# Product keys: the output product as three fp16 passes, GpSimd making the low half, the tables converted during the first attention

## The chip, the cores and the metric

One core of a Trainium2 chip runs the whole program. The metric is the device time of one execution in microseconds (us). Engines are named as in the profile: PE is TensorE (PEld its weight loads), DVE is VectorE, ACT is ScalarE, POOL is GpSimd, SP is SyncE, which here only issues DMAs.

## The reference, cut to what matters

The input x is 4 x 1024 tokens of 256 values. Four layers are added to it one after the other: an attention to a context of 77 rows, a layer of product-key experts, a second attention (rotary positions, a mask), and a layer of eight routed experts. The change is in the second of them:

```python
xn = _rmsnorm(x, norm_w)
q = (xn @ w_q.T).reshape(b, t, H, 2, DK)
sim1 = jnp.einsum('bthd,hkd->bthk', q[..., 0, :], keys[:, :, 0, :])
sim2 = jnp.einsum('bthd,hkd->bthk', q[..., 1, :], keys[:, :, 1, :])
s1, i1 = jax.lax.top_k(sim1, K)
s2, i2 = jax.lax.top_k(sim2, K)
...
fs, pk = jax.lax.top_k(all_sc, K)
fi = jnp.take_along_axis(all_idx, pk, axis=-1)
wd = expert_down[fi]
wu = expert_up[fi]
hidden = jax.nn.gelu(jnp.einsum('btd,bthkd->bthk', xn, wd), approximate=False)
hidden = hidden * jax.nn.relu(fs)
return jnp.einsum('bthk,bthkd->btd', hidden, wu)
```

There are 8 heads, 8 chosen experts for each, and 4096 experts in all, with two tables of 4096 x 256 (`expert_down`, `expert_up`).

## The kernel before

Four stages follow one another, each a block of programs for the five engines, and all engines meet between two blocks: `attention` "a0" (0 to 300 us of the span), `product_key_experts` (to 1484), `attention` "a1" (to about 1840) and `routed_experts`.

**Product keys.** No expert is gathered. For a pair of token tiles (256 tokens, 16 pairs) PE computes the product with all 4096 rows of `expert_down`, ACT takes the gelu, each hidden value is multiplied by its weight (zero unless the expert was chosen), and PE multiplies by all of `expert_up`. The first product and the similarities are each three fp16 passes (high by high, low by high, high by low), on tables that were scaled and split into two fp16 halves at the start of the stage (L958 to L967, L1126 to L1144 on DVE; L938 to L941 on ACT; the fold of query weights and keys on PE, L761 to L768). The output product (`outputs`, L828) is a plain fp32 product, 64 matmuls of 128x256 in a pair, each shown as two records.

A round `step(m)` runs as follows. On PE, for k = 0 to 7: the weights of two blocks of 8 tokens (`weights`, from the one-hot matrices `rows` and `cols`), two groups of the next pair's first product (`hidden`), a quarter of its similarities; then `turn` and `outputs(m)`. At matmul 52 of the 64, `outputs` calls `selections(m + 1)`, which waits for DVE's `sel_ready`. On DVE: `expand` (three tensor_tensor forms, L1063 to L1071, that build the one-hot matrices for one k, one k ahead), `weigh` (L1081, hidden times weight, in place in fp32); after k = 7 `winners(m + 1)`, the long chain of maxima and indices that ends in `sel_ready` (L1047), then `split`, `norm`, and `expand(m + 1, 0)`, for which the next round's first weights wait. ACT does the gelu (L917) and copies out of PSUM. POOL does nothing in this stage. Two rounds are one turn of a hardware loop.

**Attention.** One routine for both. PE, ACT and DVE run steps -3 to 32 for 32 tiles: step i holds the scores of tile i + 1, the weighted values of tile i, and on DVE the `normalise` of tile i + 3 (L523, needs the DMA of `xa`), the sum with the residual of tile i - 1 (L574, needs the DMA of `xr`). SP issues constants, the `xr` loads, the spread of the values (L229), then a list `also` (L259) of loads for the next stage, and only then the stores and further `xr` loads. The `xa` loads (with the mask rows in a1) are issued by POOL. In a0 `also` holds the query weights, keys, norm weights and `expert_down`; in a1 it holds the blank rows of `slots_d` (4160 KB) and ten tables of the routed layer.

Of the kernel before, what the change touches and what calls it, by code (L numbers as in the profile page):

```python
# [34 lines left out]
E8, CAP = 8, N // 8  # L35

# [63 lines left out]
def attention(nc, tag, x_in, x_out, mv, ctxT, wqT, wkT, wvT, woT, bmask, ident_d, rope=None, mask=None,  # L100
              identb_d=None, keep=None, also=(), fresh=False):
# [11 lines left out]
    with ExitStack() as ctx:  # L113
# [33 lines left out]
        if fresh:  # L147
            x_all, st_all = sb("x_all", [P, TILES, D]), sb("st_all", [P, TILES, 6])
        if rope:
# [50 lines left out]
        def steps(eng, step):  # L200
# [7 lines left out]
            with eng.Fori(FIRST // 2, (LAST + 1) // 2) as t:  # L208
                for c in range(2):
                    step(t * 2 + c, t, c)  # L210
# [28 lines left out]
        def _(sp):  # L239
# [14 lines left out]

            for p in range(2):
# [5 lines left out]
            with sp.Fori(0, TILES // 2 - 1) as t:  # L261
# [4 lines left out]
            for p in range(2):  # L266
                store(TILES - 2 + p, p)
# [4 lines left out]
        def _(pool):  # L272
            pool.memset(vals_bd[:], 0.0).then_inc(zeroed, 1)

            def load(i, p):
                pool.dma_start(xa[:, p, :], x_in[i]).then_inc(xa_loaded[p], 16)
                if mask is not None:
                    pool.dma_start(mi[:, p, :], mask[i]).then_inc(xa_loaded[p], 16)

            for p in range(2):  # L280
                load(p, p)
            spread_values(pool, pieces[CUT:], spread_too)
            with pool.Fori(0, TILES // 2 - 1) as t:
                for p in range(2):
                    i = t * 2 + p
                    pool.wait_ge(y_ready, i + 1)
                    pool.nop(nofuse=True)
                    if mask is not None:
                        pool.wait_ge(mask_ready, i + 1)
                        pool.nop(nofuse=True)  # L290
                    load(i + 2, p)

        @block.tensor
        def _(pe):
# [114 lines left out]
            steps(pe, step)  # L409

        @block.scalar
        def _(act):
# [39 lines left out]
            steps(act, step)  # L452

        @block.vector
        def _(dve):
# [140 lines left out]
            steps(dve, step)  # L596
# [10 lines left out]
TB = 8  # L607


class ProductKeys:  # L610


    def __init__(self, nc, ctx):
        NS = 2 * PH

        self.hid = ctx.enter_context(nc.sbuf_tensor("pb_hid", [P, 2, NF, 2 * P], F32))
        self.nw = ctx.enter_context(nc.sbuf_tensor("pb_nw", [P, DC], F32))
        self.wq = self.hid[:, 0, 0:NS, :]
        self.kT = self.hid[:, 0, NS:NS + NS * NKEYS // (2 * P), :].rearrange("p a (b k) -> p (a b) k", k=NKEYS)
        self.raw = self.hid[:, 1].rearrange("p f t -> p (f t)").rearrange("p (c n) -> p c n", c=DC)  # L620
        self.keys_loaded = ctx.enter_context(nc.semaphore("pb_keys_loaded"))
        self.down_loaded = ctx.enter_context(nc.semaphore("pb_down_loaded"))

    def loads(self, a):

        return [(self.wq, a["w_q"], self.keys_loaded), (self.kT, a["keysT"], self.keys_loaded),
                (self.nw[:], a["norm_w"], self.keys_loaded),
                (self.raw, a["down"].rearrange("p c f r -> p c (f r)"), self.down_loaded)]


def product_key_experts(nc, x_in, x_out, mv, pk, up_d, ident_d, identh_d, iota8_d, iota_d):
# [12 lines left out]
    with ExitStack() as ctx:  # L644
# [6 lines left out]
        def ps(name, shape, dt=F32):  # L651
# [21 lines left out]
        to_fit = sb("to_fit", [P, DC])
# [12 lines left out]
        hit = sb("hit", [P, 2, HS, TOPK, TOPK], BF16)  # L686
# [4 lines left out]
        w_unit = sb("w_unit", [P, 2, 2])  # L691
# [13 lines left out]
        consts, up_loaded = sem("consts"), sem("up_loaded")  # L705
        limit, most_ready, fit_ready, hi_ready, down_split, x_split = (sem(n) for n in (
            "limit", "most_ready", "fit_ready", "hi_ready", "down_split", "x_split"))
        fit_step = sem("fit_step")
        fold_ready, fold_copied, fold_split = sem("fold_ready"), sem("fold_copied"), sem("fold_split")
# [10 lines left out]

        def pair_of(ap, m):
            return ap[bass.ds(m * 2, 2)].rearrange("q p d -> p q d")

        @block.sync
        def _(sp):
# [3 lines left out]
            sp.dma_start(up[:], up_d).then_inc(up_loaded, 16)  # L729
# [30 lines left out]
        def _(pe):  # L760
            pe.wait_ge(pk.keys_loaded, 48)  # L761
            for c in range(DC):
                if c:
# [818 lines left out]
```

## Time and profile before

| | us |
|---|---|
| median of 3 runs | 2004.37 (2002.62 to 2007.88) |
| the profiled execution | 2007.74 |
| its span in the trace | 2005.9 |
| PE busy | 1803.1 (90%) |
| DVE busy | 1518.4 (76%) |
| ACT busy | 528.7 (26%) |
| POOL busy | 137.6 (7%) |
| attention a0, product keys (from, to) | 0 to 300.3, 300.3 to 1484 |

Matmuls are pipelined, so a busy PE says little by itself. What is to be read is which wait ends last at the places where one engine hands over to another.

### The profile page before, as it was taken

The numbers are of one execution on the slowest core, as the hardware profiler recorded it, in microseconds if no ns is written. First come the engines' busy times: TensorE is split into PE (matmuls) and PEld (weight loads), VectorE is DVE, ScalarE is ACT, GpSimd is POOL, SyncE is SP. The second block draws the span as 40 slices with busy tenths as digits, with TensorE's granted clock in tenths as the row PEclk, the third lists the DMA queues.
The fourth block names the chain that finished last, engine by engine and source line by source line (L and its number), as shares of the span: only waits on it lengthen the run. The fifth ranks groups of instructions, "written<-read, shape, count | busy, mean of one in ns | idle before, by whom it ended". The sixth has DMA issues, their size and how long they took to land. (4 is left out here: it accounts for less than half of the span.)

```text
span 2005.9 us, 39931 instructions
## 1 busy us (share of the span) xinstructions
PE 1803.1 (90%) x13836; PEld 1553.0 (77%) x13836; DVE 1518.4 (76%) x5071; ACT 528.7 (26%) x916; POOL 137.6 (7%) x182
## 2 busy tenths in 40 slices
PE   3999986899999999999999999999776499998676
PEld 2888874788888888888888888888655388887644
DVE  5677767988898898888888888988834378885433
ACT  1444434312212211221222122112002144443121
POOL 2000000000000000000000000000021011110534
PEclk7999996999999999999999999999988699998588
DMA  8111112000000000000000000000027711110131
GB/s 274 45 52 47 52 38 108 7 2 17 17 1 18 17 1 18 17 17 2 17 17 2 17 17 18 1 12 12 11 60 71 165 52 52 49 52 22 67 106 53
DMA packets 64525, 81.37 MB, mean 41 GB/s; under 512 B 15835, under 2 KB 57765, under 8 KB 63606
## 3 DMA queue, kind: packets, MB, share of 16 engines
q1 hardware_dynamic: 52502, 58.27, 11.1%
q0 software_dynamic: 7712, 16.88, 2.8%
q10 hardware_dynamic: 4160, 4.19, 0.7%
q8 instruction: 96, 1.57, 0.3%
q14 instruction: 55, 0.45, 0.1%
HBM read 59.05 MB, written 25.30 MB: 42 GB/s over the span
## 5 line engine op out<-in xcount | busy, mean ns | idle before, releaser
L834 PE MATMUL pe_ps_o<-pe_up,pb_hid 128*128 128x256 f32 x2048 | 449.7, 381 | 1.9 <-DVE pb_hid L1081 1.9
L834 PEld LDWEIGHTS pe_ps_o<-pe_up,pb_hid 128*128 128x128 f32 x2048 | 388.0, 191 | 54.0 <-DVE pb_hid L1081 2.1
L917 ACT ACTIVATE pb_hid<-pe_ps_h,pe_back 128x512 f32<-128x512 f32 x256 | 175.8, 687 | 500.8 <-PE pe_ps_h L809 500.8
L824 PEld LDWEIGHTS pe_ps_w<-pe_cols,pe_rows 128*128 128x128 f16 x4096 | 242.1, 124 | 54.7 <-issue 15.0
L809 PE MATMUL pe_ps_h<-pe_x_hi,pe_down_hi 128*128 128x256 f16 x1024 | 282.6, 276 | 1.1 <-ACT pb_hid L917 1.1
L809 PE MATMUL pe_ps_h<-pe_x_lo,pe_down_hi 128*128 128x256 f16 x1024 | 279.2, 273 | 0.0
L809 PE MATMUL pe_ps_h<-pe_x_hi,pe_down_lo 128*128 128x256 f16 x1024 | 279.1, 273 | 0.0
L824 PE MATMUL pe_ps_w<-pe_cols,pe_rows 128*128 128x64 f16 x4096 | 253.6, 248 | 25.1 <-DVE pe_cols L1070 12.9
L1081 DVE TENSOR_TENSOR pb_hid<-pb_hid,pe_ps_w 128x512 f32<-128x512 f32 x256 | 172.2, 684 | 73.1 <-PE pe_ps_w L824 72.7
L354 PEld LDWEIGHTS a_ps_v<-a_vals_bd,a_pT 128*128 128x128 f32 x1280 | 187.4, 192 | 31.3 <-issue 3.3
L354 PE MATMUL a_ps_v<-a_vals_bd,a_pT 128*128 (+1 forms) x1280 | 192.4, 282 | 0.2
L330 PE MATMUL a_ps_s<-a_keys_bd,a_qT 128*128 (+1 forms) x512 | 179.6, 433 | 3.1 <-DVE a_pr L541 2.7
L539 DVE TENSOR_REDUCE a_mx<-a_ps_s 128x4 f32<-128x308 f32 x256 | 121.4, 474 | 77.6 <-PE a_ps_s L330 75.9
L1070 DVE TENSOR_TENSOR pe_cols<-pe_eq,pe_selT 128x1024 f16<-128x1024 f16 x256 | 164.4, 682 | 0.0
L430 ACT ACTIVATE a_pr<-a_pr 128x616 f32<-128x616 f32 x128 | 91.8, 717 | 257.2 <-DVE a_pr L541 257.2
L1065 DVE TENSOR_TENSOR pe_rows<-pe_selT,pe_iota 128x2048 f16<-128x2048 f16 x128 | 155.8, 1217 | 0.0
L541 DVE TENSOR_TENSOR a_pr<-a_ps_s,a_mx 128x308 f32<-128x308 f32 x256 | 122.4, 478 | 8.8
L809 PEld LDWEIGHTS pe_ps_h<-pe_x_hi,pe_down_hi 128*128 128x128 f16 x1024 | 103.5, 101 | 11.6 <-ACT pb_hid L917 1.4
L809 PEld LDWEIGHTS pe_ps_h<-pe_x_lo,pe_down_hi 128*128 128x128 f16 x1024 | 103.5, 101 | 10.2
L809 PEld LDWEIGHTS pe_ps_h<-pe_x_hi,pe_down_lo 128*128 128x128 f16 x1024 | 100.2, 98 | 11.7
L425 ACT ACTIVATE a_pT<-a_ps_t 128x384 f32<-128x384 f32 (+1 forms) x256 | 102.4, 426 | 21.4 <-PE a_ps_t L340 21.3
L924 ACT ACTIVATE pe_selT<-pe_ps_t 128x1024 f16<-128x1024 f16 x16 | 16.4, 1023 | 329.3 <-PE pe_ps_t L846 329.3
(210 smaller groups left out, 2378.2 us busy)
## 6 DMA issues: line engine op xcount, KB each, us to landing
slots_d<-in_blank SPq DMA_DIRECT2D x1, 4160.0 KB, 69.8
re_taken<-slots_d SPq DMA_DIRECT2D x8, 520.0 KB, 7.1
a_x_all<-in_x ACTq DMA_DIRECT2D x4, 1024.0 KB, 14.5
a_xr<-in_x SPq DMA_DIRECT2D x32, 128.0 KB, 2.1
a_xa<-in_x POOLq DMA_DIRECT2D x32, 128.0 KB, 2.3
pb_hid<-in_down SPq DMA_DIRECT2D x1, 4096.0 KB, 18.6
x<-a_xo SPq DMA_DIRECT2D x32, 128.0 KB, 1.7
pe_x<-x SPq DMA_DIRECT2D x16, 256.0 KB, 3.0
```

Of the source, the lines that this page charges most:

```text
L330: pe.matmul(bank, qT[:, p, k // 2, :], keys_bd[:, k // 2, j // TPB, (k % 2) * GRP:(k % 2 + 1) * GRP, :], start=(mask is None), stop=True). ...
L354: last = pe.matmul(ps_v[:, u * VW:(u + 1) * VW], pT[:, k % 2, c - GROUPS[k % 2], :], vals_bd[:, i // TPB, u * UC + c, :], start=(c == 0), ...
L425: act.activation(pT[:, k % 2, 0:n], ps_t[:, k % 2, 0:n], ACT.Copy).then_inc(pT_copied, 1)
L539: dve.tensor_reduce(mx[:, p, k], s, AX.X, ALU.max).then_inc(max_ready, 1)
L541: dve.tensor_tensor(to, s, mx[:, p, k].unsqueeze(2).broadcast_to([P, GRP, SK]), ALU.subtract).then_inc(sub_ready, 1)
L809: last = pe.matmul(ps_h[:, g % 2, j, :], w_part[:, c, f, :], x_part[:, p, c, :], start=(c == 0 and n == 0), stop=(c == DC - 1 and n == 2))
L824: last = pe.matmul(ps_w[:, g % 2, :, t], rows[:, buf, at, :], cols[:, buf, k, at, :], start=(k == 0), stop=(k == PARTS - 1))
L834: last = pe.matmul(ps_o[:, q, :], hid[:, p, f, q * P:(q + 1) * P], up[:, f, :], start=(f == 0), stop=(f == NF - 1))
L917: act.activation(hid[:, p, 2 * g:2 * g + 2, :], ps_h[:, g % 2], ACT.Gelu, scale=back[:, 0:1]).then_inc(hid_ready, 1)
L1065: dve.tensor_tensor(rows[:, buf].rearrange("p t (a b) -> p t a b", b=2), selT[:, 0, at].unsqueeze(2).broadcast_to(wide), iota[:].unsqueeze ...
L1070: last = dve.tensor_tensor(cols[:, buf, part].rearrange("p t (a b) -> p t a b", b=2), halves, selT[:, 2 + part, at].unsqueeze(2).broadcast ...
L1081: dve.tensor_tensor(v, v, ps_w[:, g % 2].rearrange("p (q f) t -> p q f t", q=2), ALU.mult).then_inc(weighted, 1)
```

## The change

- `outputs` takes two fp16 halves of the weighted hidden values and of `expert_up`: 192 fp16 matmuls of 128x256 in a pair in place of 64 fp32 ones. The halves lie interleaved in the bytes of the fp32 hidden value, so each weight load reads every second fp16 number.
- DVE's `weigh` writes the product to one of four small buffers (`product`); ACT copies it to the high half (`upper`), POOL subtracts and writes the low half (`lower`). PE's `outputs` waits for all 16 low halves, DVE's `weigh` for the low half of four blocks ago.
- The tables are no longer prepared at the start of the product keys. POOL loads both during a0, DVE finds their largest values in eight pieces after steps 4 to 11 (`part_peaks`), PE folds query weights and keys before step 12, POOL reduces across partitions, scales and splits everything in pieces of 512 columns (`convert`).
- In both attentions the `xa` (and mask) loads move from POOL's queue to SP's. Those of tiles 2 to 5 are issued behind `also`, later ones follow in the order store(i), `xr` of tile i + 2, `xa` of tile i + 6.
- Smaller: `hit` shares bytes with `grid`, one more [128, 2] operation in `winners`, the column index of `cols` is laid out as 2 x column + half.

```diff
-        def steps(eng, step):
+        def steps(eng, step, between=None, during=None):
...
+            cuts = (FIRST // 2, (LAST + 1) // 2) if prep is None else (FIRST // 2, PEAKS, FOLD, FIT, (LAST + 1) // 2)
+            for a, b in zip(cuts, cuts[1:]):
+                if between and a > FIRST // 2:
+                    between(a)
+                with eng.Fori(a, b) as t:
+                    for c in range(2):
+                        step(t * 2 + c, t, c)
+                        if during and a == PEAKS:
+                            during(t, c)
...
+            def reload(i, p):
+                sp.wait_ge(y_ready, i - 1)
+                sp.nop(nofuse=True)
+                if mask is not None:
+                    sp.wait_ge(mask_ready, i - 1)
+                    sp.nop(nofuse=True)
+                load(i, p)
+
+            for p in range(2):
+                load(p, p)
             for p in range(2):
                 sp.sem_inc(stored[p], 16)
                 sp.dma_start(xr[:, p, :], x_in[p]).then_inc(xr_loaded[p], 16)
             spread_values(sp, pieces[:CUT], spread)
             for dst, src, done in also:
                 sp.dma_start(dst, src).then_inc(done, 16)
-            with sp.Fori(0, TILES // 2 - 1) as t:
+            for i in range(2, 6):
+                reload(i, i % 2)
+            with sp.Fori(0, TILES // 2 - 3) as t:
                 for p in range(2):
                     i = t * 2 + p
                     store(i, p)
                     sp.dma_start(xr[:, p, :], x_in[i + 2]).then_inc(xr_loaded[p], 16)
+                    reload(i + 6, p)
...
             spread_values(pool, pieces[CUT:], spread_too)
-            with pool.Fori(0, TILES // 2 - 1) as t:
...
+            if prep is not None:
+                pool.wait_ge(fresh_sums, TILES)
+                prep.load(pool)
+                prep.convert(pool)
...
+                if a == FOLD:
+                    pe.wait_ge(q_copied, 2 * FOLD + 2)
+                    pe.wait_ge(res_done, 2 * FOLD - 1)
+                    prep.fold_keys(pe, (ps_q[:].rearrange("p a c t -> p (a c t)"), ps_w[:]))
...
+    def part_peaks(self, dve, j):
+
+        dve.wait_ge(self.raw_loaded, 32)
+        width = DC * NF * P // TB
+        for k in range(2):
+            last = dve.tensor_reduce(self.parts[:, k, bass.ds(j, 1)], self.raw[k][:, bass.ds(j * width, width)],
+                                     AX.X, ALU.max, apply_absolute_value=True)
+        last.then_inc(self.parts_done, 1)
+
+    def fold_keys(self, pe, banks):
+
+        pe.wait_ge(self.keys_loaded, 48)
+        for n in range(4):
+            c, g = divmod(n, 2)
+            if n >= 2:
+                pe.wait_ge(self.fold_copied, n - 1)
+            for s in range(PH):
+                last = pe.matmul(banks[n % 2][:, s * NKEYS:(s + 1) * NKEYS], self.wq[:, g * PH + s, c * P:(c + 1) * P],
+                                 self.kT[:, g * PH + s, :], start=True, stop=True)
+            last.then_inc(self.fold_made, 1)
+        pe.wait_ge(self.fold_copied, 4)
...
+    def convert(self, pool):
...
+        pool.wait_ge(self.peaks_ready, 5)
+        for k in range(2):
+            load_chunk(k)
+        pool.partition_all_reduce(self.most[:], self.peaks[:], P, bass.bass_isa.ReduceOp.max).then_inc(self.most_ready, 1)
+        pool.wait_ge(self.most_ready, 1)
+        pool.tensor_scalar(self.unit[:], self.most[:], 1e-30, 1.0 / DS, ALU.max, ALU.mult).then_inc(self.most_ready, 1)
+        pool.wait_ge(self.fit_ready, 2)
...
+            for n in range(0, CHUNK, PIECE):
+                to, piece = slice(at + n, at + n + PIECE), src[:, n:n + PIECE]
+                pool.tensor_scalar(dst[:, 0, to], piece, scale, None, ALU.mult).then_inc(self.hi_made, 1)
+                pool.tensor_scalar(piece, piece, scale, None, ALU.mult).then_inc(self.hi_made, 1)
+                done += 1
+                pool.wait_ge(self.hi_made, 2 * done)
+                pool.tensor_tensor(dst[:, 1, to], piece, dst[:, 0, to], ALU.subtract).then_inc(self.lo_made, 1)
...
             def outputs(m, p, between=None):
-                pe.wait_ge(weighted, (m + 1) * NB)
+                pe.wait_ge(lo_ready, (m + 1) * NB)
...
-                        last = pe.matmul(ps_o[:, q, :], hid[:, p, f, q * P:(q + 1) * P], up[:, f, :],
-                                         start=(f == 0), stop=(f == NF - 1))
+                        for n, (h, u_part) in enumerate(((0, up_hi), (1, up_hi), (0, up_lo))):
+                            last = pe.matmul(ps_o[:, q, :], halves[:, p, f, q * P:(q + 1) * P, h], u_part[:, f, :],
+                                             start=(f == 0 and n == 0), stop=(f == NF - 1 and n == 2))
...
+            def upper(m, p, g):
+
+                act.wait_ge(weighted, m * NB + g + 1)
+                act.activation(block_of(p, g, 0), product[:, g % NT], ACT.Copy).then_inc(hi_ready, 1)
+
             def step(m, p, turns=True):
                 for g in range(HG):
                     gelu(m + 1, 1 - p, g)
+                    if g:
+                        upper(m, p, g - 1)
                     if g == HG // 2 - 1:
                         similarities(m + 1, 0)
+                upper(m, p, HG - 1)
                 similarities(m + 1, 1)
...
+            def lower(m, p, g):
+
+                pool.wait_ge(hi_ready, m * NB + g + 1)
+                pool.tensor_tensor(block_of(p, g, 1), product[:, g % NT], block_of(p, g, 0), ALU.subtract).then_inc(lo_ready, 1)
...
                     dve.wait_ge(w_ready, m * NB + g + 1)
-                    v = hid[:, p].rearrange("p f (q t) -> p q f t", q=2)[:, :, :, g * TB:(g + 1) * TB]
-                    dve.tensor_tensor(v, v, ps_w[:, g % 2].rearrange("p (q f) t -> p q f t", q=2),
-                                      ALU.mult).then_inc(weighted, 1)
+                    if not (isinstance(m, int) and m == 0 and g < NT):
+                        dve.wait_ge(lo_ready, m * NB + g - (NT - 1))
+                    v = hid[:, p].rearrange("p f (q t) -> p (f q) t", q=2)[:, :, g * TB:(g + 1) * TB]
+                    dve.scalar_tensor_tensor(product[:, g % NT], v, shrink[:], ps_w[:, g % 2],
+                                             ALU.mult, ALU.mult).then_inc(weighted, 1)
```

## Rows read from the trace of the kernel before

**Rows 1.** Busy time by stretch: from:to, length, each engine's busy us (instructions), PE clock, DMA

```profile
120.00:160.00 40.00, 40.00 (x279) 35.42 (x278) 29.13 (x77) 17.52 (x40) 2.69 (x5) 1.00 0.16 49
722.40:762.80 40.40, 40.40 (x474) 35.44 (x472) 35.38 (x70) 11.87 (x17) 0.00 (x0) 1.00 0.07 21
```

**Rows 2.** Timeline of PE at two hand-overs: start, length, what, [idle before <- releaser]

```profile
717.33 0.40 PE L846 MATMUL pe_ps_t<-pe_identh,pe_sel 128*128 128x128 f16 x4 [0.23 <-DVE pe_sel L1045]
...
786.16 0.40 PE L846 MATMUL pe_ps_t<-pe_identh,pe_sel 128*128 128x128 f16 x4
...
792.98 0.45 PE L824 MATMUL pe_ps_w<-pe_cols,pe_rows 128*128 128x64 f16 x5 [1.62 <-DVE pe_cols L1070]
```

**Rows 3.** Timeline of DVE between the same two rounds

```profile
760.34 1.86 DVE L995 MAX8 pe_top<-pe_sim 128x8 f32<-128x64 f32 x14
...
791.56 1.28 DVE L1070 TENSOR_TENSOR pe_cols<-pe_eq,pe_selT 128x1024 f16<-128x1024 f16 x2
```

**Rows 4.** Timelines of DVE and ACT inside a round, one k

```profile
740.12 0.68 DVE L1063 TENSOR_TENSOR pe_eq<-pe_selT,pe_iota 128x1024 f16<-128x1024 f16 x1
740.72 1.22 DVE L1065 TENSOR_TENSOR pe_rows<-pe_selT,pe_iota 128x2048 f16<-128x2048 f16 x1
741.86 1.28 DVE L1070 TENSOR_TENSOR pe_cols<-pe_eq,pe_selT 128x1024 f16<-128x1024 f16 x2
...
742.14 0.69 ACT L917 ACTIVATE pb_hid<-pe_ps_h,pe_back 128x512 f32<-128x512 f32 x1 [0.62 <-PE pe_ps_h L809]
```

**Rows 5.** L809 alone in one stretch (PE, PEld, clock); costliest weight loads by line

```profile
739.29:741.93 2.64, 2.64 (x24) 2.28 (x24) 1.00 0.00 0
...
L834 PEld LDWEIGHTS pe_ps_o<-pe_up,pb_hid 128*128 128x128 f32 x2048 | 388.0, 191 | 54.0 <-DVE pb_hid L1081 2.1
L809 PEld LDWEIGHTS pe_ps_h<-pe_x_lo,pe_down_hi 128*128 128x128 f16 x1024 | 103.5, 101 | 10.2
```

**Rows 6.** Timelines: the same DVE operation at the start of a1 and of a0

```profile
1484.71 4.63 POOL L273 MEMSET a_vals_bd<- 128x5440 f32 x1 [1228.54 <-POOLq L644]
1484.75 4.62 DVE L58 TENSOR_SCALAR a_ln_a<-mv 128x32 f32<-128x32 f32 x1 [1.23 <-PEq L644]
...
32.39 0.18 DVE L58 TENSOR_SCALAR a_ln_a<-mv 128x32 f32<-128x32 f32 x1
```

**Rows 7.** Timeline of the start of the product keys, all engines

```profile
300.35 7.06 PE L766 MATMUL pe_ps_s<-pb_hid 128*128 128x64 f32 x32 [2.87 <-PEq L113]
...
300.49 8.62 DVE L960 TENSOR_REDUCE pe_peak<-pb_hid 128x2 f32<-128x8192 f32 x1
...
319.15 0.17 DVE L58 TENSOR_SCALAR pe_ln_a<-mv 128x32 f32<-128x32 f32 x1
...
324.22 1.09 PE L780 MATMUL pe_ps_t<-pe_ident,pe_y 128*128 128x128 f32 x4 [8.45 <-DVE pe_y L977]
...
334.22 0.61 PE L793 MATMUL pe_ps_s<-pe_fold_hi,pe_x_hi 128*128 128x512 f16 x1 [5.82 <-DVE pe_x_lo L1122]
...
339.56 1.11 ACT L910 ACTIVATE pe_sim<-pe_ps_s,pe_back 128x1024 f32<-128x1024 f32 x1 [1.26 <-PE pe_ps_s L793]
...
343.53 1.10 DVE L995 MAX8 pe_top<-pe_sim 128x8 f32<-128x64 f32 x8
```

**Rows 8.** Start of a1: timelines of SP and DVE, and DVE's waits (us, times, longest)

```profile
1509.70 40.51 SPq L260 DMA_DIRECT2D rd_wr<-in_wr  x1
...
1577.23 0.46 SPq L265 DMA_DIRECT2D a_xr<-x  x1
...
1515.36 0.40 DVE L523 TENSOR_SCALAR a_y<-a_xa,mv,a_scale 128x256 f32<-128x256 f32 x1
...
1594.65 0.42 DVE L574 TENSOR_TENSOR rd_rows<-a_ps_w,a_xr 128x256 f32 x1 [24.16 <-DMA a_xr<-x]
...
DVE a_y L523 <- DMA a_mi<-in_mask: 18.7, 2, 10.5
```

**Rows 9.** Timeline of PE: the output product of the last pair

```profile
1451.61 29.58 PE L834 MATMUL pe_ps_o<-pe_up,pb_hid 128*128 128x256 f32 x128 [1.94 <-DVE pb_hid L1081]
```

More of the change, by code:

```diff
@@ L273, in _ @@
             pool.memset(vals_bd[:], 0.0).then_inc(zeroed, 1)
[L275 to L281, printed above, removed]
-            spread_values(pool, pieces[CUT:], spread_too)
-            with pool.Fori(0, TILES // 2 - 1) as t:
[L284 to L291, printed above, removed]
+            spread_values(pool, pieces[CUT:], spread_too)
+            if prep is not None:
+                pool.wait_ge(fresh_sums, TILES)
+                prep.load(pool)
+                prep.convert(pool)
         @block.tensor
@@ L450, in step, with fold @@
                 exps(i + 1, (c + 1) % 2, 1)
-            steps(act, step)
+            def fold(a):
+                if a == FOLD:
+                    prep.copy_fold(act, (ps_q[:].rearrange("p a c t -> p (a c t)"), ps_w[:]))
+            steps(act, step, between=fold)
         @block.vector
@@ L594, in step, with between, during @@
                     dve.tensor_copy(mv[:, bass.ds(i - 1, 1), :], ag[:].unsqueeze(1))
-            steps(dve, step)
+            def between(a):
+                if a == FOLD:
+                    prep.find_peaks(dve)
+                if a == FIT:
+                    prep.fit_scales(dve)
+            def during(t, c):
+                prep.part_peaks(dve, t * 2 + (c - 2 * PEAKS))
+            steps(dve, step, between=between, during=during if prep is not None else None)
 KH = PH * TOPK
@@ L607 @@
 TB = 8
+CHUNK = 2048
+NT = 4
+SHRINK = 2.0 ** -26
 class ProductKeys:
-    def __init__(self, nc, ctx):
-        NS = 2 * PH
[L616 to L622, printed above, removed]
@@ L785, in similarities @@
                 i = m * 2 + q
-                if quarter == 0:
-                    if isinstance(i, int) and i == 0:
-                        pe.wait_ge(fold_split, 1)
-                    else:
-                        pe.wait_ge(sim_ready, i)
+                if quarter == 0 and not (isinstance(i, int) and i == 0):
+                    pe.wait_ge(sim_ready, i)
                 g, k = divmod(quarter, DC)
@@ L861, in _ @@
             turn(0)
-            pe.wait_ge(limit, 4)
-            for k in range(2):
-                last = pe.transpose(ps_o[0:1, 0, k * P:(k + 1) * P], peaks[:, k:k + 1], ident[:])
-            last.then_inc(most_ready, 1)
-            pe.wait_ge(limit, 5)
-            pe.matmul(ps_o[:, 1, 0:2], one_row[:], most[:], start=True, stop=True).then_inc(most_ready, 1)
             pe.wait_ge(x_split, 1)
@@ L890, in _ @@
         def _(act):
-            act.wait_ge(pk.keys_loaded, 48)
-            for c in range(DC):
-                act.wait_ge(fold_ready, c + 1)
-                act.activation(fold[:, c * NS * NKEYS:(c + 1) * NS * NKEYS], ps_s[:].rearrange("p g n -> p (g n)"), ACT.Copy,
-                               scale=nw[:, c:c + 1]).then_inc(fold_copied, 1)
             scale_act(act)
@@ L936, in _ @@
             turned(0, 0)
-            act.wait_ge(fit_ready, 1)
-            act.activation(fold_hi[:].rearrange("p c n -> p (c n)"), fold, ACT.Copy, scale=fit[:, 1:2]).then_inc(hi_ready, 1)
-            for c in range(DC):
-                act.activation(down_hi[:, c].rearrange("p f r -> p (f r)"), raw[:, c], ACT.Copy,
-                               scale=to_fit[:, c:c + 1]).then_inc(hi_ready, 1)
             for q in range(2):
```

198 lines of the change are left out of this document (124 added, 74 removed).

## The prediction

> **What bounds the kernel now.** I read the busy time by stretch first: inside a round of the product keys (k = 0 to 7, 40.4 us) PE is never idle and DVE is busy 35.4 us of it; in the attention a0 PE is full too, with DVE at 29.1 of 40 [rows 1]. The busy share does not say what a faster output product is worth, so the second view is the timeline of PE where a round ends. The output product stands between two rounds, and in its last quarter PE transposes what DVE has chosen (`selections`). PE reaches that place at the moment when DVE is done: it waited 0.23 us for DVE at 717.33 and not at all at 786.16. Then it waited 1.62 us for DVE's one-hot columns at 792.98 [rows 2]. The third view, DVE's timeline, shows why: from the last `weigh` to the first columns of the next round DVE runs through, 760.34 to 792.84 (the two records of L1070 together end there) [rows 3]. So the 16 rounds are PE's for k = 0 to 7, and **DVE's chain** (`winners`, `expand`) from there to the next round. The two rounds shown are 68.83 us apart [rows 2]. The last view is the start of the two stages around it.
>
> **Output product.** Removed: 64 fp32 matmuls, the last pair's in 29.58 us with nothing beside it [rows 9]. Added: 192 fp16 passes of 128x256; 24 such passes of the hidden product took 2.64 us, 0.11 us each [rows 5], so 21.1 us, 8.5 us less for a pair. In the 15 pairs with a next round PE arrives earlier at `selections` and waits there for the same `sel_ready`: the gain is what PE was late against DVE, 0.2 us in every second round, nothing in the others [rows 2], about -2 us in all. DVE's chain gains a [128, 2] operation, bounded by the 0.17 us of another tiny one [rows 7]: +2. Only the last pair keeps its gain, less the new tail of one `upper` (0.7, the gelu of that shape [rows 4]) and one `lower` (1.2, below): -8.5 + 2.1 = -6.4. ACT's 16 `upper` of a pair (11 us) fit beside its 11.87 busy of 40.4 [rows 1]. `weigh` keeps its shape and its one PSUM input; the wait before `outputs` for POOL's last block, some 3 us, is hidden as PE would wait for `sel_ready` anyhow. Whether PE's clock falls in these pauses, no row shows; at half the clock the 36 passes behind `selections` take 7.9 us instead of 4.0, where DVE needs 5 to 7 (786.16 to 792.84 [rows 2, 3]): 0 to +3 us a round. I take 0, as the clock stood at 1.00 in the rounds [rows 1].
>
> **GpSimd's subtraction.** No row shows POOL reading SBUF. Its clear of 5440 columns took 4.63 us [rows 6], 0.85 ns a column, 0.44 us for 512. With two reads and one write this gives 0.87 us if the write runs beside the reads and 1.3 us if the three go in turn; I take 1.2, near the upper end, since the clear shows one stream and no overlap. Throughput is no matter (16 x 1.2 = 19 us of a 69 us round). What matters is DVE. While that clear ran, a DVE operation of 32 columns that takes 0.18 us in a0 was held from 1484.75 to 1489.37, as long as the clear [rows 6]. So DVE can be **held for a whole POOL instruction**. Whether the two-input fp16 operations of `expand` are held too, no row shows. If not: 0. If so: `expand` is 3.1 us in a k of 5.05 (740.12 to 743.14, first and last of its four [rows 4]), DVE has 40.4 - 35.4 = 5.0 us free over eight k, 0.63 each [rows 1]. POOL's two blocks come when ACT is through, one gelu and one copy after each hidden group: about 2.3 and 3.7 us after `expand` began (the gelu at 742.14 stands between [rows 4]). The first falls inside `expand`, the second just behind it until DVE has slipped 0.6 us. One collision a k makes DVE's k 4.42 + 1.2 = 5.62, +0.57; two make it 6.82, +1.77. Over the seven k that hold an `expand`: 4 to 12 us a round; with 0.87 and 1.3 for the block, 1.7 to 13.8. As a slipping DVE moves out of the way of one of the two, I take 5.5 us a round, **+88 us** in 16 rounds (27 to 220).
> The Trainium skill has this as a rule (SBUF — State Buffer, Who interferes with whom): a DVE instruction with two SBUF inputs contends with a GpSimd one that reads SBUF, and the second to start is blocked until the first ends; by it `expand` is held, by the row alone it is open. The Trainium skill (GPSIMD Engine Reference, Elementwise — side-by-side cycle accounting) gives 4497 ns for an fp32 addition of two inputs over 2048 columns; scaled to 512 that is an estimate of 1.1 us, by which a round would lose about 5 us.
>
> **Tables prepared in a0, gain at the start of the product keys.** Gone are both folds, the maxima, the fit and the splits. What stays up to the first `winners`: 319.15 to 324.22 (scale, norm), 324.22 plus 3.1 (turn, two copies, split), 334.22 to 340.67 (first similarities and their copy) [rows 7], and some 1.3 for a start that nothing hides: 16 us after 300.3, so 316.3 in place of 343.53. DVE's chain sets the first round, so -27.2.
>
> **Price in a0.** The fold goes to PE, which is full there [rows 1]: two passes of 7.06 us [rows 7] and about 1 us for the last copy, +15. `part_peaks`: 8192 columns took 8.62 us [rows 7], so 1.08 for 1024, 2.2 us a tile over 8 tiles, against (40 - 29.1)/40 of a 7.7 us tile = 2.1 us that DVE has free: it does not quite fit and comes in one piece; +4 (0 to 9). POOL's reduction across partitions has two tiles, some 13 us, before DVE waits for it; no row bears on its length: 0 to +20, I take +2. The cut of the loop into four and loads of 10.5 MB beside `xa`: +1 (0 to 5). POOL's 36 pieces of three operations are at most 3 us each (two of two streams, one of three), 108 us in the 145 left: hidden; above 4 us a piece the product keys wait for it. Sum +22 (15 to 45).
>
> **Price in a1.** SP's list `also` is stuck: the issue of `rd_wr` behind the 4160 KB of blank rows took 40.51 us, SP was through only at 1577, and the `xr` load issued at 1577.23 released DVE at 1594.65 [rows 8]. Before, `xa` did not stand in that queue: tile 2 was normalised at 1515.36 and tiles 3 and 5 waited 18.7 us in all for their mask rows [rows 8]. Now `xa` and mask of tile 2 are issued behind the list, where `xr` was, so tile 2 is normalised at about 1594.6. From normalise(2) to the sum of tile 2 are four steps: 1515.36 to 1594.65 less the waits of 24.2 and 18.7 is 36.4 us [rows 8]; after one long stall rather than three I take 34. The sum then comes at 1628 where it came at 1594.65; with POOL's traffic gone the list may end a little earlier: **+33** (29 to 37).
>
> **Sum.** a0 +22, start of the product keys -27.2, last output -6.4, hand-overs -2 + 2, a1 +33: +21 without the hold, +109 with it. The profiled execution took 2007.7, 3.4 above the median; against the median: 2026 and **2114**.
>
> **Rivals.**
> 1. **No hold** in `expand` (POOL's reads pass beside DVE's): 2026, 2010 to 2045. For it: that the held operation of rows 6 stood against a write, and no row shows a read.
> 2. **The list drains early** (this ends faster): if POOL's `xa` traffic slows the blank rows, SP is through sooner without it. It decides where tile 2's `xa` lands before 1560: at 1545 the sum of tile 2 comes at 1579, -15 in place of +33, and without a hold the kernel takes about 1978. Against it: the `rd_wr` issue was blocked 40 us [rows 8] while POOL loaded only five tiles of 166 KB.
> 3. **Slow strided weights.** Weight loads of fp16 take 101 ns, hidden under a pass of 110; those of fp32, with 4 bytes a column as the interleaved halves have, 191 [rows 5]. If they stay so, 192 x 0.19 = 36.5 us: `selections` comes 52/64 through, 30 us after the start and 3 us of wait, 10 us behind DVE; 15 x 11 + 15 = +180 on top of 2026: about 2205. Against it: fp32 loads carry twice the bytes.
>    The Trainium skill (TensorE: Matmul & The Clock Gate, Weight-path perf modes) allows its fast load column steps far above 2, which speaks against this rival; no row here shows a strided fp16 load.
> 4. **POOL's conversion is late**: at 5 us a piece the product keys start 36 us later, 2062 without the hold.
>
> **How the numbers follow.** Hold 0.52 (2053 to 2246 by its bounds, most of it 2060 to 2190), no hold 0.24, early list 0.08, slow weights 0.07, late conversion 0.04, other 0.05. The forecast is the hold's, 2114. The range takes in no hold and nearly all of the hold: 2012 to 2190 holds 0.8. Faster by over 0.3% (below 1998; about what a measurement here can tell): the early list and a little else, 0.10; within 0.3%: 0.05; slower: 0.85.
>
> **What would show it.** In the trace after: a PE wait of 3 to 7 us at `selections` in each round (right: the product's gain is lost to DVE's chain); POOL's blocks of 0.9 to 1.3 us with `expand` operations beside them at 1.2 to 2 us in place of 0.68 and 1.22 (the hold), else unchanged (rival 1); the spacing of output passes 0.11 or 0.19; the `xa` wait of tile 2 in a1 of 75 us or so; PE's fold of 15 us in a0 and no gap at the end of a0. Wrong would be a round under 68 us, or tile 2 of a1 normalised before 1560 less the shift of the stage.

## The result, and the profile after

The kernel after takes **2127.47 us** (median of 4 runs, 2126.34 to 2132.58), the kernel before 2005.47 (2002.62 to 2007.88) beside it: ratio 1.0616, 95% interval 1.0602 to 1.0630. It is 122 us slower; 2114 was predicted. The profiled execution has a span of 2126.7 us, before 2005.9, so 120.8 us are to be found in the trace.

Five times of DVE cut the span into stages: the last sum of a0, the start of the product keys, the first and the last `pe_grid` (one in each `winners`, 16 in all, so 15 rounds lie between), and the last `pe_xo`. The first lines give both `pe_grid` times: the line of before, then that of after (view of one line: operation, count, ns of one, first to last start).

```profile
L1000 DVE TENSOR_TENSOR pe_grid<-pe_top x16: 1203/1204/1211, 354.2 to 1399.5; 128x1024 f32<-128x1024 f32 x16
```

```profile
L1144 DVE TENSOR_TENSOR pe_grid<-pe_top x16: 1199/1204/1210, 378.2 to 1476.6; 128x1024 f32<-128x1024 f32 x16
```

| part of the span | before | after | difference | predicted |
|---|---|---|---|---|
| a0, to its last sum | 297.6 | 328.9 | +31.3 | +22 |
| last sum to the start of the product keys | 2.7 | 22.2 | +19.5 | 0 |
| from there to the first `pe_grid` | 53.9 | 27.1 | -26.8 | -27.2 |
| 15 rounds | 1045.3 (69.7 each) | 1098.4 (73.2 each) | +53.1 | } +81.6 |
| last `pe_grid` to the last `pe_xo` | 82.1 | 92.5 | +10.4 | } (hold 88, hand-overs 0, product -6.4) |
| the rest (a1, routed) | 524.3 | 557.6 | +33.3 | +33 |

**The rounds.** From the costliest groups of after (busy us, mean ns of one, idle before). They answer to [rows 4 and 5]:

```profile
L1099 POOL TENSOR_TENSOR pe_hid<-pe_product,pe_hid 128x512 f16<-128x512 f32 x256 | 395.9, 1559 | 800.0 <-ACT pe_hid L1062 797.8
L1215 DVE TENSOR_TENSOR pe_cols<-pe_eq,pe_selT 128x1024 f16<-128x1024 f16 x256 | 230.1, 938 | 0.0
L1210 DVE TENSOR_TENSOR pe_rows<-pe_selT,pe_iota 128x2048 f16<-128x2048 f16 x128 | 200.8, 1569 | 0.0
L1228 DVE SCALAR_TENSOR_TENSOR pe_product<-pe_hid,pb_shrink,pe_ps_w 128x512 f32<-128x512 f32 x256 | 180.5, 738 | 15.1 <-PE pe_ps_w L970 8.6
```

The operation for `cols` took 0.68 us before and takes 0.94, that for `rows` 1.22 and now 1.57. In the last pair, where no other work hides it, the timelines show single operations: DVE's `expand` for two k, and below it POOL's blocks beside them:

```profile
1500.65 0.68 DVE L1208 TENSOR_TENSOR pe_eq<-pe_selT,pe_iota 128x1024 f16<-128x1024 f16 x1
1501.25 1.22 DVE L1210 TENSOR_TENSOR pe_rows<-pe_selT,pe_iota 128x2048 f16<-128x2048 f16 x1
1502.39 1.28 DVE L1215 TENSOR_TENSOR pe_cols<-pe_eq,pe_selT 128x1024 f16<-128x1024 f16 x2
...
1518.72 0.68 DVE L1208 TENSOR_TENSOR pe_eq<-pe_selT,pe_iota 128x1024 f16<-128x1024 f16 x1
1519.32 2.29 DVE L1210 TENSOR_TENSOR pe_rows<-pe_selT,pe_iota 128x2048 f16<-128x2048 f16 x1
1521.53 2.35 DVE L1215 TENSOR_TENSOR pe_cols<-pe_eq,pe_selT 128x1024 f16<-128x1024 f16 x2
```

```profile
1500.97 3.84 POOL L1099 TENSOR_TENSOR pe_hid<-pe_product,pe_hid 128x512 f16<-128x512 f32 x1 [30.49 <-ACT pe_hid L1062]
...
1519.03 3.70 POOL L1099 TENSOR_TENSOR pe_hid<-pe_product,pe_hid 128x512 f16<-128x512 f32 x2 [2.70 <-ACT pe_hid L1062]
```

In the first k DVE was at work when POOL's block began (1500.97). DVE kept its old durations, and POOL's block took 3.84 us, to 1.1 us after `expand` ended at 1503.67. In the second k POOL began first (1519.03), and DVE's operation for `rows` stands 1.07 us longer; that for `cols` then meets POOL's next block. So here the one that started second was held, and which engine pays depends on the order. A k with two collisions for DVE lasts 6.4 us, where the last pair of the kernel before has 4.1.

PE's side of the same story, answering to [rows 2] (timeline of PE at a hand-over, then where the hardware loop turns; in brackets the idle time before):

```profile
757.36 0.40 PE L993 MATMUL pe_ps_t<-pe_identh,pe_sel 128*128 128x128 f16 x4 [3.98 <-DVE pe_sel L1190]
...
837.12 1.34 PE L970 MATMUL pe_ps_w<-pe_cols,pe_rows 128*128 128x64 f16 x21 [1.48 <-DVE pe_cols L1215]
840.18 0.78 PE L970 MATMUL pe_ps_w<-pe_cols,pe_rows 128*128 128x64 f16 x11 [1.72 <-issue]
```

At the two hand-overs of [rows 2] PE waited 0 and 0.23 us for `sel_ready`; in the 15 rounds now it waits 1.1 to 4.6 us, 2.9 in the mean, after some 3 us for POOL's last block in front of the product. The faster product arrives early and stands.

**The end of a0 and the start of the product keys** (DVE, then POOL's last piece), answering to [rows 7]:

```profile
328.87 0.42 DVE L602 TENSOR_TENSOR a_xo<-a_ps_w,a_xr 128x256 f32<-128x256 f32 x1 [1.34 <-PE a_ps_w L414]
...
351.09 0.18 DVE L59 TENSOR_SCALAR pe_ln_a<-mv 128x32 f32<-128x32 f32 x1 [20.57 <-PEq L114]
...
367.56 2.12 DVE L1139 MAX8 pe_top<-pe_sim 128x8 f32<-128x64 f32 x16 [6.45 <-ACT pe_sim L1043]
```

```profile
344.65 1.56 POOL L772 TENSOR_SCALAR pb_up<-a_x_all,pb_fit 128x512 f16<-128x512 f32 x1
346.19 1.56 POOL L773 TENSOR_SCALAR a_x_all<-a_x_all,pb_fit 128x512 f32<-128x512 f32 x1
347.84 1.15 POOL L776 TENSOR_TENSOR pb_up<-a_x_all,pb_up 128x512 f16<-128x512 f32 x1
```

All engines meet at the block's end, and POOL comes 20 us late. From the start at 351.1 to the first `winners` are the 16.5 us that were predicted as 16.

**The start of a1**, answering to [rows 8] (SP, then DVE):

```profile
1597.27 38.93 SPq L284 DMA_DIRECT2D rd_wr<-in_wr  x1
...
1662.65 1.24 SPq L265 DMA_DIRECT2D a_xa<-x  x1
```

```profile
1680.51 0.41 DVE L551 TENSOR_SCALAR a_y<-a_xa,mv,a_scale 128x256 f32<-128x256 f32 x1 [77.53 <-DMA a_mi<-in_mask]
```

Tile 2's load is issued 66 us after the blank rows at the head of the list (1596.60), and DVE stands for 77.5 us.

### The profile page after: what moved, and what is told of

Its sections match the earlier page's. It is cut to its first block and busy times, and to the rows that moved or that the text cites. A ratio compares the mean times of both kernels' runs of the same rounds, so it can differ in the third digit from the quotient of the medians.

```text
span 2126.7 us, 42950 instructions
## 1 busy us (share of the span) xinstructions
PE 1743.9 (82%) x14856; PEld 1480.4 (70%) x14856; DVE 1648.2 (77%) x5100; ACT 686.4 (32%) x1171; POOL 644.0 (30%) x465
## 5 line engine op out<-in xcount | busy, mean ns | idle before, releaser
L1099 POOL TENSOR_TENSOR pe_hid<-pe_product,pe_hid 128x512 f16<-128x512 f32 x256 | 395.9, 1559 | 800.0 <-ACT pe_hid L1062 797.8
L981 PE MATMUL pe_ps_o<-pb_up,pe_hid 128*128 128x256 f16 x3072 | 377.5, 290 | 49.0 <-POOL pe_hid L1099 49.0
L981 PEld LDWEIGHTS pe_ps_o<-pb_up,pe_hid 128*128 128x128 f16 x3072 | 317.6, 104 | 105.2 <-POOL pe_hid L1099 33.5
L955 PE MATMUL pe_ps_h<-pe_x_hi,pb_down 128*128 128x256 f16 x2048 | 361.8, 276 | 1.1 <-ACT pe_hid L1050 1.1
L1050 ACT ACTIVATE pe_hid<-pe_ps_h,pb_back 128x512 f32<-128x512 f32 x256 | 175.9, 688 | 389.0 <-PE pe_ps_h L955 389.0
L955 PE MATMUL pe_ps_h<-pe_x_lo,pb_down 128*128 128x256 f16 x1024 | 280.6, 274 | 0.0
L955 PEld LDWEIGHTS pe_ps_h<-pe_x_hi,pb_down 128*128 128x128 f16 x2048 | 204.9, 100 | 24.3 <-ACT pe_hid L1050 1.4
L1062 ACT ACTIVATE pe_hid<-pe_product 128x512 f16<-128x512 f32 x256 | 193.9, 769 | 40.9 <-DVE pe_product L1228 39.8
L1228 DVE SCALAR_TENSOR_TENSOR pe_product<-pe_hid,pb_shrink,pe_ps_w 128x512 f32<-128x512 f32 x256 | 180.5, 738 | 15.1 <-PE pe_ps_w L970 8.6
L955 PEld LDWEIGHTS pe_ps_h<-pe_x_lo,pb_down 128*128 128x128 f16 x1024 | 104.1, 102 | 10.7
```

The costliest lines, as they stand in the source:

```text
L955: last = pe.matmul(ps_h[:, g % 2, j, :], w_part[:, c, f, :], x_part[:, p, c, :], start=(c == 0 and n == 0), stop=(c == DC - 1 and n == 2))
L981: last = pe.matmul(ps_o[:, q, :], halves[:, p, f, q * P:(q + 1) * P, h], u_part[:, f, :], start=(f == 0 and n == 0), stop=(f == NF - 1 and ...
L1050: act.activation(hid[:, p, 2 * g:2 * g + 2, :], ps_h[:, g % 2], ACT.Gelu, scale=back[:, 0:1]).then_inc(hid_ready, 1)
L1062: act.activation(block_of(p, g, 0), product[:, g % NT], ACT.Copy).then_inc(hi_ready, 1)
L1099: pool.tensor_tensor(block_of(p, g, 1), product[:, g % NT], block_of(p, g, 0), ALU.subtract).then_inc(lo_ready, 1)
L1228: dve.scalar_tensor_tensor(product[:, g % NT], v, shrink[:], ps_w[:, g % 2], ALU.mult, ALU.mult).then_inc(weighted, 1)
```

## The experiments

The theory: the rounds are DVE's, and POOL's reads hold `expand`; the rest of the loss is late conversion, DVE and PE work added to a full a0, and SP's queue in a1. Its rivals are in each expectation. All times are medians; the kernel before took 2004 to 2007 us beside each of them.

**1 and 2. What of POOL's subtraction holds DVE.** In `lower`, one line (with an empty instruction for the wait):

```diff
-                pool.tensor_tensor(block_of(p, g, 1), product[:, g % NT], block_of(p, g, 0), ALU.subtract)
+                pool.memset(block_of(p, g, 1), 0.0)                         # e1
+                pool.tensor_copy(block_of(p, g, 1), product[:, g % NT])     # e2
```

> The kernel after, but POOL fills the low half of each block with zeros in place of subtracting (the low half of the hidden values is left out of the output product). POOL then writes the same 512 columns and reads nothing. Held by POOL's reads: the four operations of expand go back to their durations of before (0.68, 1.22, 0.68 us), a round from 73.2 to about 69 us, 16 x 4 = 64 us less: about 2063. Held by any POOL work: each collision costs as long as a fill of 512 columns, some 0.5 us, so half of the loss stays: about 2095. Rounds longer because of the hand-over over ACT and POOL and not because of a hold: the order is unchanged, 2115 to 2127.

> The kernel after, but POOL copies the product to the low half in place of subtracting: one input read instead of two (the output is then computed from wrong low halves). Held by any POOL read: the columns operation stays at 0.9 us or more in the mean, and if the copy takes about as long as the one-input operation in a0 (1.56 us) rather than 1.16, the loss is as large or larger: 2115 to 2150. Held only by a second read of POOL: as with the fill, about 2063.

Measured: 2083.73 us with the fill, 2082.44 with the copy. The groups with the fill:

```profile
L1100 POOL MEMSET pe_hid<- 128x512 f16 x256 | 171.3, 673 | 981.0 <-ACT pe_hid L1062 981.0
L1216 DVE TENSOR_TENSOR pe_cols<-pe_eq,pe_selT 128x1024 f16<-128x1024 f16 x256 | 164.9, 687 | 0.0
L1211 DVE TENSOR_TENSOR pe_rows<-pe_selT,pe_iota 128x2048 f16<-128x2048 f16 x128 | 156.2, 1220 | 0.0
```

and with the copy:

```profile
L1100 POOL CAST pe_hid<-pe_product 128x512 f16<-128x512 f32 x256 | 235.8, 930 | 915.8 <-ACT pe_hid L1062 915.8
L1216 DVE TENSOR_TENSOR pe_cols<-pe_eq,pe_selT 128x1024 f16<-128x1024 f16 x256 | 200.1, 824 | 0.0
L1211 DVE TENSOR_TENSOR pe_rows<-pe_selT,pe_iota 128x2048 f16<-128x2048 f16 x128 | 156.3, 1221 | 0.0
```

With a POOL that only writes, `expand` has its old durations to within 5 ns (687 and 1220, before 682 and 1217): the hold is shown, and it is POOL's reading that does it. A read of one input holds as well (`cols` at 0.82). Against the expectation it costs no time: it is shorter, 0.93 us, and falls on one of the two operations only. That the 0.14 x 16 = 2.2 us a round that it adds fit into what DVE has free is the reading that goes with this. The hold costs 2127.5 - 2083.7 = **44 us**, not the 64 that were expected here: a round of the fill's kernel is (1446.1 - 378.0)/15 = 71.2 us and not 69, from this line of it:

```profile
L1145 DVE TENSOR_TENSOR pe_grid<-pe_top x16: 1202/1206/1211, 378.0 to 1446.1; 128x1024 f32<-128x1024 f32 x16
```

(A little of the 44 need not be the hold: with the fill PE waits 2.43 us for POOL's last block of the last pair and not 4.13, and DVE no longer waits 3.2 us in all for a free buffer.) So 1.5 us a round, 23 us in 15, are not the hold's. Most of them, 17 us, lie in the five rounds in which the hardware loop turns: between two `pe_grid` such a round has 73.1 to 74.8 us (before 70.6 to 70.9), and those between them, without a turn, 69.4 to 69.5 (before 69.2). Where the loop turns, PE stops in the middle of the first weights for 1.3 to 1.9 us with no releaser, as it does before 840.18 above, and once its granted clock was 0.50 in the 2 us behind the stop (684 to 686 in the fill's kernel; 1.00 at 840.18). Before, the same 32 matmuls ran through at that place. Why the stop comes was not tried.

**3. Does the output product set the round?** In the kernel before:

```diff
-                    for f in range(NF):
+                    for f in range(0, NF, 2):
```

> The kernel before with only every second matmul of the output product (half of the hidden values is left out): each pair's product is 14.8 us shorter. DVE's chain sets the round: only the last pair gains, 14.8, and PE's small lateness at selections: about 1987. The product sets the round: 16 x 14.8 = 237 us less, about 1768.

Measured: 1999.07 us, ratio 0.9971 (0.9961 to 0.9980): 6 us less, where a bound product gives 237. The premise holds. But 6 is not 17: the last pair gains its 13.5 us (68.6 from the last `pe_grid` to the last `pe_xo`, before 82.1), and the rounds lose 0.4 us each. Windows of one hand-over (from:to, length, PE, PEld, DVE, ACT, POOL busy, granted clock, DMA) show the clock of a PE that waits 11 us, the likely reason for the 0.4:

```profile
704.00:710.00 6.00, 4.49 (x21) 3.61 (x19) 5.44 (x40) 0.00 (x0) 0.00 (x0) 1.00 0.00 1
710.00:716.00 6.00, 0.00 (x0) 0.00 (x0) 5.34 (x28) 0.00 (x0) 0.00 (x0) 0.71 0.00 0
716.00:722.00 6.00, 2.06 (x8) 1.79 (x9) 4.57 (x14) 1.02 (x1) 0.00 (x0) 0.50 0.00 0
722.00:728.00 6.00, 4.89 (x50) 4.12 (x50) 5.90 (x8) 0.00 (x0) 0.00 (x0) 0.94 0.00 0
```

**4. SP's queue in a1.** The loads of `xa` and mask of the second attention alone go back to POOL (`load` and its loop as before, `if mask is not None`).

> The kernel after, but in the second attention alone the xa and mask loads are issued by POOL as in the kernel before, and SP's list is as before. The stall comes from the place of the loads in SP's queue: tile 2 is normalised some 10 us after tile 1 instead of 77.5 us, the stage is 33 us shorter, about 2094. The stall comes from the blank rows' traffic itself, wherever the loads are issued: no change, 2120 to 2130.

Measured: 2093.82 us, 33.7 less. DVE's waits at the start of a1 are those of before again (24.0 for `xr`, 18.8 for the mask rows): the added 33 us come from the place in the queue.

**5 and 11. What a0 pays.** In `convert` the second scaling is dropped (5); in `part_peaks` an eighth of each piece is read (11):

```diff
-                pool.tensor_scalar(piece, piece, scale, None, ALU.mult).then_inc(self.hi_made, 1)
...
-            last = dve.tensor_reduce(self.parts[:, k, bass.ds(j, 1)], self.raw[k][:, bass.ds(j * width, width)],
+            last = dve.tensor_reduce(self.parts[:, k, bass.ds(j, 1)], self.raw[k][:, bass.ds(j * width, width // 8)],
```

> The kernel after, but the conversion in the first attention does two operations a piece and not three: the second scaling is left out (the low halves of all tables are then computed from the unscaled values). A piece takes 1.57 + 1.16 = 2.73 us instead of 4.32, 36 pieces 98 us, done at about 290 of the span, before the attention's last sum at 329. The 20 us in which all engines wait for POOL at the end of the first attention come from the conversion's length: they vanish, about 2107. They come from something else at that place (loads of the chunks, the meeting of the engines): no change, 2120 to 2130.

> The kernel after, but part_peaks reads only the first eighth of each piece (the maxima are those of a part of the tables). The two operations of a tile then take 0.3 us each instead of 1.1. The eight tiles with part_peaks lose their 1.7 us each because DVE has no room for 2.2 us in one piece: 13 us less, about 2114. If the attention is longer by its loads and by POOL's traffic instead: 2122 to 2128.

Measured: 2108.95 and 2115.53 us, 18.5 and 12 less. In 5, POOL's last piece begins at 290.8 and DVE enters the product keys at once (1.22 us idle where it was 20.57):

```profile
292.43 1.16 POOL L775 TENSOR_TENSOR pb_up<-a_x_all,pb_up 128x512 f16<-128x512 f32 x1
```

```profile
330.99 0.18 DVE L59 TENSOR_SCALAR pe_ln_a<-mv 128x32 f32<-128x32 f32 x1 [1.22 <-PEq L114]
```

In 11 the last sum of a0 comes at 317.7 and not 328.9, but the wait for POOL stays (19.3 us), as POOL starts earlier by the same amount.

**6 to 10. The stall of a1 itself, and a kernel that is faster than both.** The blank rows at the head of `also` depend on nothing. They are taken out of the list and issued by SP in the product keys, behind the first loads (6: kernel after; 7: kernel before), or in the last pairs (9, 10):

```diff
-        return [(slots_d, blank, self.filled)] + [(t[:], a[n], self.loaded) for n, t in zip(names, here)]
+        return [(t[:], a[n], self.loaded) for n, t in zip(names, here)]
...
             residual(0)
+            sp.dma_start(*fill[:2]).then_inc(fill[2], 16)                   # 6, 7, 8
...
                     residual(m + 1)
+                if m == PAIRS - 3:
+                    sp.dma_start(*fill[:2]).then_inc(fill[2], 16)           # 9, 10
```

8 and 10 also keep one part of the change: fold and `expert_down` are prepared in a0 as in the kernel after, while `expert_up`, `weigh` and `outputs` are those of before. In 10 the `xa` and mask loads of a1 also go back to POOL, as in 4.

> The kernel after, but the blank rows of slots_d (4160 KB) are written by SP in the first rounds of the product keys instead of at the start of the second attention. The blank rows at the head of the list hold SP's queue there: tile 2's wait of 77.5 us goes, and with it the 24 + 19 us that the kernel before lost at the same place: 33 + 43 = 76 us less, about 2051 (2045 to 2065). The ten tables behind them hold the queue as well: at most half of it, 2085 or more.

> The kernel before, but with the blank rows of slots_d written in the first rounds of the product keys. The three waits at the start of the second attention (24.2 and 18.7 us) go: about 1962 (1955 to 1975). If the loads of the routed layer's tables or the meeting of the engines take their place, less: 1980 to 2005.

> Blank rows written early, and of the change only the preparation in the first attention, for the fold and expert_down alone (20 pieces instead of 36, part_peaks of one table); the output product is the fp32 one of before, without ACT's copies and POOL's subtraction in the rounds; the xa loads stay on SP's queue. Against the kernel before with early blank rows: the start of the product keys 27 us earlier; the first attention longer by the fold 8, the later start 3 to 5, the wait for the reduction across partitions 5, half of the maxima 4 to 7: 20 to 25 us, with no wait for POOL at its end (20 x 4.32 = 86 us from 188 on). So 2 to 7 us less than that kernel: about 1957. If DVE's rounds are longer by the other small edits too (one wait more, grid and hit in the same bytes): 1962 to 1980.

> The kernel before, but with the blank rows of slots_d written while the last three pairs of the product keys run, when SP has no more token loads to issue. Written in the first rounds, they made the first round 72.5 us instead of 70.0, since SP's queue was held with the next loads behind them. If that is the cause, the first round is 70 again: 1962 to 1963. If the fill costs DMA time wherever it stands, no change: 1965.

> Of the change only the preparation of the fold and of expert_down in the first attention, with the fp32 output product of before; the blank rows written in the last pairs; in the second attention the xa and mask loads on POOL's queue as before. Against the same kernel with the rows written early and xa on SP (1984): the first round 85.1 to 70 us, the second attention 492.7 to 477 us from its start to the end: 1984 - 15 - 15.5 = 1954. That is 8 us below the kernel before with late blank rows: the preparation in the first attention gains a little once it takes neither a second table nor the queue. Rival: the first round is long because the product keys start earlier than the loads that they need (pair 2 and 3 of x): then it stays near 80 and the time is 1965.

Measured: 6: 2074.81; 7: 1965.65 (ratio to before 0.9805); 8: 1984.32; 9: **1961.14** (0.9782, 0.9768 to 0.9795); 10: **1959.48** (0.9776, 0.9762 to 0.9790).

7 and 9 came as expected: the 43 us of a1 are gone (from the last `pe_xo` to the end 476.9 us in 7, before 524.3), and 9 has its first round back at 69.9 us. 6 and 8 missed by 24 and 27 us, in two places. First, `xa` on SP costs 15 us even without the rows: with only the ten tables ahead of it, the time from the last `pe_xo` to the end is 491.6 and 492.7 us; in 10, with these loads on POOL again, it is 477.4. Second, the first round takes 81.9 and 85.1 us. That is not, as the expectation of 9 had it, a token load held in SP's queue: no wait for one shows. In 8 PE stops three times with no releaser while the rows are written, 11.0 us in all. PE's timeline of 8 shows two of the stops, and below are the windows around the longest (the last three columns are granted clock, DMA share and GB/s):

```profile
383.72 0.38 PE L943 MATMUL pe_ps_h<-pe_x_hi,pb_down 128*128 128x256 f16 x2 [1.93 <-issue]
...
400.34 0.58 PE L943 MATMUL pe_ps_h<-pe_x_hi,pb_down 128*128 128x256 f16 x2 [5.37 <-issue]
```

```profile
382.00:392.00 10.00, 8.28 (x91) 7.08 (x91) 7.18 (x10) 2.75 (x4) 0.00 (x0) 1.00 1.04 66
392.00:402.00 10.00, 4.63 (x48) 3.79 (x46) 4.37 (x7) 0.69 (x1) 0.00 (x0) 0.76 0.54 62
402.00:412.00 10.00, 10.00 (x109) 8.28 (x108) 6.07 (x9) 3.18 (x4) 0.00 (x0) 0.90 0.01 2
```

The stops end with the rows' traffic of some 65 GB/s. All five kernels with moved rows have such stops while the rows are written: 7.5 us in two stops in 6, 2.7 in 7, and in 9 and 10, with the rows written late, none in the first rounds but one of 2.6 and 3.8 us in the last pair, where the kernel before has none. A full share of the DMA engines is not what they need: in the windows of 8 it is mostly near 1.0, in those of 6 it is 0.3 to 0.9 at the same GB/s. That PE's own instructions, which come by DMA too (the profile's page lists queues of the kind "instruction"), were late is the reading that fits; it was not tested by itself.

10 came at 1959.5 where 1954 was expected (the late stop of 3.8 us is part of the miss), and 9 and 10 overlap. Preparing fold and `expert_down` in a0 brings the first `pe_grid` to 348.0 us (9: 354.9), a0 being 20 us longer and the start 27 us shorter; the rounds (69.9 each, 69.7 in 9) and the last pair give most of it back, and the last `pe_xo` is at 1480.3 (1482.6). No gain that these runs can tell.

## Why the prediction was right

The sign and the mechanism stand. That the time is only 13 us off is partly luck, as errors of the sum cancel: the hold was taken 44 us too large, and against it stand 23 us in the rounds that are not the hold's, 19.5 of late conversion, 9 in a0 and 3 in the last product that the sum did not have.

- **What bounds the kernel.** Right: DVE's chain, shown by experiment 3.
- **Output product.** Right for the rounds: no gain. A pass takes 0.105 us (57 in 6 us at full clock in the last product), so slow strided weights, rival 3, is out. In the last pair DVE's wait fell from 29.7 to 26.7 us, a gain of 3.0 and not 6.4. The tail was as said: PE waited 4.13 us for POOL's last block, where it had waited 1.94 for DVE. But the 192 passes took 23.84 us and not 21.1, as the first ran at a granted clock of 0.63:

```profile
1544.85 23.84 PE L981 MATMUL pe_ps_o<-pb_up,pe_hid 128*128 128x256 f16 x192 [4.13 <-POOL pe_hid L1099]
```

```profile
1546.00:1552.00 6.00, 6.00 (x37) 4.53 (x36) 0.00 (x0) 0.00 (x0) 0.00 (x0) 0.63 0.00 0
1552.00:1558.00 6.00, 6.00 (x57) 5.37 (x56) 0.00 (x0) 0.00 (x0) 0.00 (x0) 1.00 0.00 0
```

- **Clock, taken as 0.** A little too low. After the wait at `selections` at 757.36 the granted clock falls to 0.51 to 0.64 for some 4 us. The 33 passes that are left there (the prediction counted 36) take 5.43 us, and PE comes to the next weights 0.7 us after DVE's columns are ready (762.16), where it came 0.2 us after them in the kernel before (722.37):

```profile
757.60 5.43 PE L981 MATMUL pe_ps_o<-pb_up,pe_hid 128*128 128x256 f16 x33
762.87 1.95 PE L970 MATMUL pe_ps_w<-pe_cols,pe_rows 128*128 128x64 f16 x32
```

```profile
758.00:760.00 2.00, 2.00 (x14) 1.54 (x13) 1.42 (x4) 0.90 (x1) 0.00 (x0) 0.64 0.00 0
760.00:762.00 2.00, 2.00 (x12) 1.41 (x11) 2.00 (x3) 0.00 (x0) 0.00 (x0) 0.51 0.00 0
```

  `weigh` also did not keep its duration (0.74 and 0.75 with the fill, before 0.68: 1 us a round). But the fill's kernel, with the same waits, is only 0.2 to 0.3 us longer than before in the loop's rounds without a turn, so the clock and `weigh` account for little. Of the 23 us that the sum did not have, 17 lie where the loop turns, and their cause stays open.
- **The hold, +88.** The mechanism is right, the size was twice what it is: 44. DVE's `expand` grew by 0.26 x 16 + 0.35 x 8 + 0.06 x 8 = 7.4 us a round, of which DVE's 5 free us hide most; 2.0 of the 73.2 are left, 30 us in 15 rounds, and 14 in the last pair, where PE has no next pair's product and DVE alone sets the time. The term that was mis-sized is the 5.5 us a round. By the prediction's own working it stands for 1.2 collisions of 1.2 us in each k; the groups give 7.4/8 = 0.93 us a k, less than one of 1.07 us, and less the 0.63 us that DVE has free this leaves 0.30 in each of seven k, the 2 us that were measured. The prediction let DVE pay for each meeting; POOL pays too, whenever it starts second (its mean is 1.56 us against 1.16 alone). The Trainium skill (SBUF — State Buffer, Who interferes with whom) says that such a DVE instruction contends with a GpSimd one that reads SBUF and not with one that only writes: the traces agree, 938 ns beside the subtraction, 824 beside the copy, 687 beside the fill.
- **Start of the product keys, -27.2.** Right, -26.8.
- **a0, +22.** Measured +31.3: a later first sum +5.4 (0 to 5 allowed, 1 taken; whether by the 10 MB of tables beside `xa` or by `xa` on SP's queue was not tested), `part_peaks` 7 to 8 times 1.73, so +13 (4 taken: two operations of 1.22 us in one piece push PE's next scores back 1.5 us, and DVE's free time in the tile cannot take them), the fold +8.1 (15 taken), the reduction +4.7 (2 taken). The fold was mis-read: [rows 7] has 32 matmuls in 7.06 us, and the windows show why, a granted clock of 0.50 there. In a0, where PE is busy, it is 1.00 and all 64 take 7.1:

```profile
300.35:303.35 3.00, 3.00 (x14) 3.00 (x15) 2.96 (x2) 0.00 (x0) 0.00 (x0) 0.50 0.44 122
```

- **POOL's conversion, taken as hidden.** Wrong, +19.5. Rival 4 was given as "at 5 us a piece"; a piece took 1.56 + 1.56 + 1.16 = 4.3 us, above the limit of 4 that the prediction itself named. The bound of 3 us came from counting streams; the operation with one input and a scale from memory (1.56 us) is slower here than that with two inputs (1.16).
- **a1, +33.** Right: +33.3, tile 2's wait 77.5 us where some 75 was said. Experiment 4 gives 33.7. Rival 2, an early end of the list, is out: the issue behind the blank rows was blocked 38.9 us.

## What to carry to other kernels

Before an engine's step is made faster, ask who waits at its end: here the product stood between two parts of DVE's chain, and a product that was to be 8.5 us a pair shorter bought only a longer wait and a lower clock in the 15 rounds. Work handed to an idle GpSimd is not free for DVE: if it reads SBUF beside two-input operations, a meeting in which DVE starts second cost DVE 1.07 us of a 1.16 us subtraction here, so count the meetings and the free time that covers them. A large transfer without dependencies belongs where nothing waits behind it in its queue: moving 4 MB of blank rows out of the head of one list was worth 2.2% (9 against before).

## What the hardware showed

- GpSimd, 512 columns in fp32: two inputs subtracted 1.16 us, one input times a scalar from memory 1.56 us, a cast beside DVE's work 0.93, a clear of every second fp16 0.67. That one input is slower than two was not expected; the clear of [rows 6] scaled to 512 columns is 0.44.
- A collision is felt on both sides: POOL's subtraction, 1.16 us alone in a0, has a mean of 1.56 beside `expand`, and the one that began behind DVE at 1500.97 took 3.84 us, as DVE's operations followed one another without a gap.
- DVE's copy of four statistics (128x4) took 0.17 us before and 0.59 in the mean in the kernel with POOL's fill, though that only writes, while the two-input operations were untouched (one copy began at 573.78 behind a fill that began at 573.68, and both ended at 574.4):

```profile
L1250 DVE COPY mv<-pe_ag 128x4 f32 x12 | 7.1, 592 | 2.5 <-DVE pe_ag L1247 2.5
```
